# Attention over 128 graphs: scores of two items in one TensorE block, and another order of VectorE's work

**Profiler page.** How to read it: one execution, slowest core, us unless ns; L and a number is a source line. 1 busy time by engine, 2 the same in 40 slices (tenths; PEclk the granted TensorE clock), 3 DMA queues, 4 the chain that set the end, 5 groups by cost and what they waited for, 6 DMA issues and landing times.

```text
span 982.3 us, 27870 instructions
## 1 busy us (share of the span) xinstructions
PE 929.8 (95%) x10374; PEld 692.6 (71%) x10374; DVE 840.8 (86%) x1816; ACT 629.0 (64%) x1546; POOL 645.4 (66%) x1036
## 2 busy tenths in 40 slices
PE   1579999999999999999999999999999999999985
PEld 0357777777777777777777777777777777777763
DVE  3459999999898998989898998989898998989883
ACT  2357676666667676666667676666667676666661
POOL 2467767677676767677676767677676767677621
PEclk9699999999999999999999999999999999999997
DMA  6048988998999889898999989998998889888865
GB/s 163 16 73 159 180 172 153 173 179 170 162 175 176 167 160 176 163 175 166 184 157 170 179 170 163 164 185 163 163 176 176 167 160 176 175 162 166 158 117 125
DMA packets 460358, 157.48 MB, mean 160 GB/s; under 512 B 425872, under 2 KB 460176, under 8 KB 460224
## 3 DMA queue, kind: packets, MB, share of 16 engines
q1 hardware_dynamic: 458528, 154.33, 84.0%
q10 hardware_dynamic: 1600, 1.18, 0.4%
q0 software_dynamic: 96, 0.20, 0.1%
HBM read 29.82 MB, written 25.17 MB: 56 GB/s over the span
## 4 chain that ended last, share of the span: by engine, by line
PE 91%; DVE 1%; DMA 1%; POOL 1%; ACT 1%; issue 0%; SPq 0%; POOLq 0%; DVEq 0%; ACTq 0%
PE ps_proj L211 76%; PE ps_scores L604 8%; PE ps_ctx L648 2%; PE ps_ctx L650 2%; PE ps_ctx L652 2%; DMA c_turned<-c_half 1%; POOL resid L298 1%; DMA p_turned<-p_half 0%; ACT ps_scores L404 0%; DVE qk_lo L441 0%; DVE w_lo L428 0%; ACT h_rows L379 0%; DVE y_out L501 0%; POOL c_half L307 0%; DVE masked L466 0%
## 5 line engine op out<-in xcount | busy, mean ns | idle before, releaser
L211 PE MATMUL ps_proj<-h_turned,w_hi 128*128 128x256 f16 x2304 | 396.1, 275 | 13.2 <-DVE w_lo L428 11.3
L211 PE MATMUL ps_proj<-h_turned,w_lo 128*128 128x256 f16 x1152 | 315.6, 274 | 0.0
L370 ACT ACTIVATE qk_hi<-ps_proj,b_up 128x256 f16<-128x256 f32 x384 | 179.9, 470 | 164.5 <-PE ps_proj L211 164.4
L211 PEld LDWEIGHTS ps_proj<-h_turned,w_hi 128*128 128x128 f16 x2304 | 207.7, 98 | 50.3 <-issue 15.3
L441 DVE SCALAR_TENSOR_TENSOR qk_lo<-ps_proj,b_up,qk_hi 128x256 f16<-128x256 f32 x384 | 183.1, 477 | 64.0 <-ACT qk_hi L370 64.0
L404 ACT ACTIVATE ps_scores<-masked,neg_max 128x128 f32<-128x128 f32 x768 | 232.4, 358 | 3.2 <-DVE neg_max L472 3.0
L305 POOL CAST c_half<-context 128x384 f16<-128x384 f32 x128 | 64.6, 504 | 238.0 <-DVE context L509 238.0
L211 PE MATMUL ps_proj<-w_hi,h_turned 128*128 128x384 f16 x768 | 189.4, 329 | 10.7 <-DVE qk_lo L441 5.5
L211 PE MATMUL ps_proj<-w_hi,c_turned 128*128 128x384 f16 x768 | 190.2, 330 | 8.4 <-DMA c_turned<-c_half 8.4
L397 ACT ACTIVATE v_hi<-ps_proj 128x384 f16<-128x384 f32 x128 | 63.2, 494 | 131.4 <-PE ps_proj L211 131.4
L338 POOL TENSOR_TENSOR resid<-x_in,out_bias 128x384 f32<-128x384 f32 x124 | 123.7, 997 | 9.9
(11 more groups left out here) (61 smaller groups left out, 1616.3 us busy)
## 6 DMA issues: line engine op xcount, KB each, us to landing
x_in<-in_x_dram SPq DMA_DIRECT2D x64, 384.0 KB, 3.9
out_dram<-y_out SPq DMA_DIRECT2D x64, 384.0 KB, 3.0
adj_in<-in_adj_dram SPq DMA_DIRECT2D x64, 32.0 KB, 2.6
h_turned<-h_half SPq DMA_TRANSPOSE x128, 4.0
p_turned<-p_half SPq DMA_TRANSPOSE x128, 4.6
c_turned<-c_half SPq DMA_TRANSPOSE x128, 2.9
w_raw<-in_L_gnn_Wq_dram SPq DMA_DIRECT2D x1, 576.0 KB, 9.6
w_raw<-in_L_gnn_Wk_dram ACTq DMA_DIRECT2D x1, 576.0 KB, 11.1
```

The costliest lines, as they stand in the source:

```text
L211: last = nc.tensor.matmul(o, w, m, start=start and i == 0, stop=stop and i == len(pairs) - 1)
L370: nc.scalar.activation(qk_hi[:, parity, a, c, :], proj_bank(g, c)[:, 0:PAIR], ACT.Identity, bias=b_up[:, a, c:c + 1]).then_inc(s_chunk_hi[ ...
```

**Timings so far.**

| | before |
|---|---|
| time, median of 3 runs | 985.23 us (985.2 to 985.9) |
| the profiled execution's own time | 984.17 us |
| its span | 982.3 us |
| PE busy | 929.8 us, 95% |
| DVE busy | 840.8 us, 86% |
| ACT busy | 629.0 us, 64% |
| POOL busy | 645.4 us, 66% |
| DMA queue 1, share of 16 engines | 84.0% |
| chain that ended last, share by engine | PE 91%, every other engine 1% or less |
| granted TensorE clock, 60 us to 940 us | 1.00 |
| scores matmuls (L604) | 2304 of 64x128, 216 to 220 ns each |

**Reference program.**

```python
def reference(x, adj, Wq, bq, Wk, bk, Wv, bv, Wf, bf):       # x: (128, 128, 384), adj: (128, 128, 128) bool
    h = jnp.maximum(_layernorm(x, axis=-1), 0.0)
    q = _heads(h @ Wq + bq)                                 # 6 heads of 64
    k = _heads(h @ Wk + bk)
    v = _heads(h @ Wv + bv)
    scores = jnp.einsum('bhqd,bhkd->bhqk', q, k) / np.sqrt(64)
    bias = jnp.where(adj, 0.0, -9000000000000000.0)[:, None]
    probs = jax.nn.softmax(scores + bias, axis=-1)
    ctx = jnp.einsum('bhqk,bhkd->bhqd', probs, v)
    ctx = ctx.transpose(0, 2, 1, 3).reshape(b, s, H)
    return x + ctx @ Wf + bf
```

**Change tried.** TensorE runs the scores of both items of a pair one after the other, in the even slot, behind chunk 2 instead of behind chunk 0; an odd slot has no scores. The second of the two waits for the low half of the item that used the same PSUM buffer, the one before the pair. On VectorE an even slot now runs: chunk 0, low half of the probabilities, chunk 1, chunk 2, mask, row maximum. An odd slot keeps the order that every slot had: chunk 0, mask, chunk 1, row maximum, chunk 2, low half. No instruction is added or removed, and ScalarE, GpSimd and the DMA queues keep their order.

```diff
--- before.py
+++ after.py
@@ -442,6 +442,30 @@
                                                        b_up[:, a, c:c + 1], qk_hi[:, parity, a, c, :], ALU.add,
                                                        ALU.subtract).then_inc(s_chunk_lo[c], 1)
 
+                def mask_scores():
+                    if has(g):
+                        done(dve, s_scores, g)
+                        done(dve, s_mask, g)
+                        done(dve, s_exp, g - 2)
+                        nc.vector.scalar_tensor_tensor(masked[:, s % 2, :, :], scores[s % 2], score_scale,
+                                                       mask[:, at(s, 0), :].unsqueeze(1).broadcast_to([P, 2, C * S]),
+                                                       ALU.mult, ALU.add).then_inc(s_masked, 1)
+
+                def row_max():
+                    if has(g):
+                        done(dve, s_masked, g)
+                        nc.vector.tensor_reduce(neg_max[:, s % 2, :, :],
+                                                masked[:, s % 2, :, :].rearrange("p r (c k) -> p r c k", c=C),
+                                                AX_X, ALU.max, negate=True).then_inc(s_max, 1)
+
+                def low_half():
+                    p = g - SPLIT_BEHIND
+                    if has(p):
+                        ring = (s - SPLIT_BEHIND) % 2
+                        done(dve, s_p_hi, p)
+                        nc.vector.tensor_tensor(p_half[:, ring, 1, :].rearrange("p (r n) -> p r n", r=2), scores[ring],
+                                                p_half[:, ring, 0, :].rearrange("p (r n) -> p r n", r=2), ALU.subtract).then_inc(s_p_lo, 1)
+
                 m = g + STATS_AHEAD
                 if has(m):
                     i = at(s, STATS_AHEAD)
@@ -459,32 +483,25 @@
                                             ALU.mult, ALU.add)
                     nc.vector.tensor_scalar(neg_mean[:, i:i + 1], mean_var[:, i, 0:1], -1.0, None,
                                             ALU.mult).then_inc(s_stats, 1)
-                if has(g):
-                    done(dve, s_scores, g)
-                    done(dve, s_mask, g)
-                    done(dve, s_exp, g - 2)
-                    nc.vector.scalar_tensor_tensor(masked[:, s % 2, :, :], scores[s % 2], score_scale,
-                                                   mask[:, at(s, 0), :].unsqueeze(1).broadcast_to([P, 2, C * S]),
-                                                   ALU.mult, ALU.add).then_inc(s_masked, 1)
-                chunk(1)
-                if has(g):
-                    done(dve, s_masked, g)
-                    nc.vector.tensor_reduce(neg_max[:, s % 2, :, :],
-                                            masked[:, s % 2, :, :].rearrange("p r (c k) -> p r c k", c=C),
-                                            AX_X, ALU.max, negate=True).then_inc(s_max, 1)
+                if s % 2 == 0:
+                    low_half()
+                    chunk(1)
                 if g == FIRST + EARLY:
                     rest(2)
                     rest(1)
                     dve.wait_ge(s_bvwf, 1)
                     dve.wait_ge(s_bf, 16)
                     nc.vector.tensor_tensor(out_bias[:, :], ps_ctx[:, 0:H], bf_rows[:, :], ALU.add).then_inc(s_out_bias, 1)
-                chunk(2)
-                p = g - SPLIT_BEHIND
-                if has(p):
-                    ring = (s - SPLIT_BEHIND) % 2
-                    done(dve, s_p_hi, p)
-                    nc.vector.tensor_tensor(p_half[:, ring, 1, :].rearrange("p (r n) -> p r n", r=2), scores[ring],
-                                            p_half[:, ring, 0, :].rearrange("p (r n) -> p r n", r=2), ALU.subtract).then_inc(s_p_lo, 1)
+                if s % 2 == 0:
+                    chunk(2)
+                    mask_scores()
+                    row_max()
+                else:
+                    mask_scores()
+                    chunk(1)
+                    row_max()
+                    chunk(2)
+                    low_half()
                 if has(k):
                     done(dve, s_v_hi, k)
                     vi = k % V_RING
@@ -585,25 +602,23 @@
                     weights_ready(a)
                     split_matmuls(proj_bank(g, c)[:, 0:PAIR], pairs, True, True).then_inc(s_chunk[c], 1)
 
+                def pair_scores(s, half):
+                    cur, _ = pair_of(s, 0)
+                    tok = slice(half * S, (half + 1) * S)
+                    for c in range(C):
+                        for i, (q, kk) in enumerate(((qk_hi, qk_hi), (qk_lo, qk_hi), (qk_hi, qk_lo))):
+                            for r in range(2):
+                                rows = slice(r * D, (r + 1) * D)
+                                last = nc.tensor.matmul(scores[half][:, r, c * S:(c + 1) * S], q[rows, cur, 0, c, tok],
+                                                        kk[rows, cur, 1, c, tok], start=(i == 0), stop=(i == 2))
+                    last.then_inc(s_scores, 1)
+
                 if has(k):
                     if a == 0:
                         landed(pe, s_h_turned[at(s, PROJ_AHEAD)], k // 4)
                         landed(pe, s_h_turned[at(s, PROJ_AHEAD + 1)], k // 4)
                     done(pe, s_chunk_lo[2], k - 1)
                     chunk(0)
-                if has(g):
-                    cur, half = pair_of(s, 0)
-                    if half == 0:
-                        done(pe, s_chunk_lo[2], g + 1)
-                    done(pe, s_p_lo, g - 2)
-                    tok = slice(half * S, (half + 1) * S)
-                    for c in range(C):
-                        for i, (q, kk) in enumerate(((qk_hi, qk_hi), (qk_lo, qk_hi), (qk_hi, qk_lo))):
-                            for r in range(2):
-                                rows = slice(r * D, (r + 1) * D)
-                                last = nc.tensor.matmul(scores[s % 2][:, r, c * S:(c + 1) * S], q[rows, cur, 0, c, tok],
-                                                        kk[rows, cur, 1, c, tok], start=(i == 0), stop=(i == 2))
-                    last.then_inc(s_scores, 1)
                 if has(k):
                     done(pe, s_v_lo, k - 1)
                     chunk(1)
@@ -612,6 +627,12 @@
                     else:
                         done(pe, s_chunk_lo[1], k - 1)
                     chunk(2)
+                if has(g) and s % 2 == 0:
+                    done(pe, s_chunk_lo[2], g + 1)
+                    done(pe, s_p_lo, g - 2)
+                    pair_scores(s, 0)
+                    done(pe, s_p_lo, g - 1)
+                    pair_scores(s, 1)
                 if has(k):
                     done(pe, s_chunk_lo[0], k)
                     tok = slice(a * S, (a + 1) * S)
```

**Effect.** The kernel now needs 0.62% less time.

| | before | after |
|---|---|---|
| time, median of 6 runs each | 985.42 us | 979.14 us (977.72 to 981.67) |
| ratio, 95% interval | | 0.9938 (0.9925 to 0.9951) |
| span of the profiled execution | 982.3 us | 977.4 us |
| one pair of slots, mean over some 200 us or more of the steady part | 14.26 us | 14.15 us |

The kernel became 0.62% faster, 6.3 us. The pair of slots is measured in the trace by the distance between the same scores matmul in different pairs: before 206.77 us for 14.5 pairs (496.30 to 703.07), after 608.42 us for 43 pairs (201.79 to 810.21). 0.11 us a pair, 62 times, is 6.8 us.

What follows compares the result with a forecast made beforehand. TensorE bounded the steady part at 14.24 us a pair; saving 0.20 us allowed 14.04, but a VectorE and ScalarE loop held 14.14. So 0.10 us a pair, 62 pairs, 6 to 7 us: 978.5 us, range 972 to 988.

Steps and rivals of the forecast that it cites:

- The main cause: TensorE, around the 64-row scores matmuls: going in and out costs 0.20 us, saved once in a pair by one block.
- TensorE could run a pair in 14.04 us: TensorE, steady part: a pair of slots, 14.24 us before, could take 14.04 us with one switch fewer.
- second scores block's wait: TensorE, even slot: the low half comes at about the moment TensorE arrives, so little more is lost.
- forecast loop: VectorE and ScalarE alone, chunk 0 through row maximum and exponentials: odd slot 6.37 us, even 7.77 us, together 14.14 us.
- 0.07 us between row maximum and exponentials: Odd slot, ahead of ScalarE's exponentials: 0.07 us, one part of that slot's 6.37 us.
- The slower side: Loop longer by 0.2 us a pair, for instance by a late low half on TensorE: 992 us; chance of slower 0.23.

**Why the prediction was right.**

**The main cause.** Between 128-row matmuls and 64-row ones TensorE loses about 0.2 us, 0.09 to 0.10 us on the way in, as much on the way out, and 0.015 us in the first step of the block. Before, each slot had one scores block, so a pair of slots paid this twice; the change joins the two blocks and pays it once. The run that splits them again, with the second block behind the values and all else as changed, shows it: 986.16 us, against 985.4 us before and 979.14 us with the joined blocks. Its pair takes 14.26 us, as before the change. The forecast had this cause and its size, 0.20 us a pair. What the switch consists of stays open: 64-row matmuls here also run two at a time, and no run took the two apart.

**Why only half of it arrived.** TensorE could run a pair in 14.04 us, the forecast said, but a loop of waits among the engines would hold it at 14.14 us. Both numbers came out: 14.15 us measured after the change, and 14.05 us once the low half of the probabilities was ready earlier, in the run that took it ahead of chunk 0 in even slots (972.54 us). So 0.21 us was to be had in a pair, and 0.11 us arrived.

**Which loop held it: here the step named the wrong one, by 0.03 us.** The forecast put the limit on a loop of VectorE and ScalarE alone: low half, chunks 1 and 2, mask, row maximum, exponentials, and on to the next chunk 0. Of the second scores block's wait it said that little more would be lost by it. With the low half delayed by 0.43 us behind chunk 1, and VectorE's way from chunk 0 to the row maximum nearly as long (4.20 us for 4.16), the kernel took 1006.44 us and the pair grew by 0.43 us. The row maximum was then done 0.43 us before the exponentials, which waited for the copy of the values. The loop that held the pair thus goes through TensorE: low half, second scores block, values, the matmuls up to the next slot's values, ScalarE's copy of them, exponentials, chunk 0, low half, 14.15 us. The forecast loop is 14.12 us long: an extra VectorE operation of 0.20 us in even slots, placed where only this loop meets it, lengthened the pair by 0.17 us (990.08 us). One term of the forecast's sum, 0.07 us between row maximum and exponentials, stands in no row; after the change it is 0.04 us (516.28 to 516.32), twice in a pair. So the loop that sets the time had not been summed up, and that the forecast time came out even so is luck in part: the two loops happen to be almost equally long.

**The slower side.** The forecast named a late low half as the strongest way to a slower kernel, 992 us for 0.2 us a pair. The mechanism is real, and it is the very loop that sets the time: TensorE waits 0.085 us between the two blocks of the changed kernel, and with the low half 0.43 us later the pair was 0.43 us longer. Only its size was far smaller than the 0.2 us: without this wait the row maximum's loop would have held the pair at 14.12 us instead of 14.15.

**The change stands or falls as a whole.** The new VectorE order without the joined blocks took 997.71 us, since chunk 2 then comes 0.30 us later on TensorE and the new order puts mask and row maximum behind it. The joined blocks without the new order took 1373.42 us: the second block waits 3.6 us for the low half, and behind that stall the granted clock is 0.50 instead of 1.00. The order is no gain of its own; it is what lets the blocks be joined.

**What a change of height costs.** In the traces 0.09 to 0.10 us go at each change between 128 and 64 rows, and none between pairs of 64-row matmuls, which start 0.055 us apart, also across the two joined blocks when nothing is waited for. Changes of operands among 128-row matmuls cost nothing either: after the change the values start 0.11 us behind a 256-column matmul of an odd slot's chunk 2. The Trainium skill says in "TensorEngine Tiling (Array Packing)", Key Properties, that changing the tiling mode drains TensorE, while changing only the tile doesn't. The traces agree with that as to where time is lost; the drain itself no trace shows. In "TensorE: Matmul & The Clock Gate", Back-to-back issue gap, the Trainium skill gives N/2.4 + 2.5 ns for an isolated warm matmul, 56 ns at 128 columns, and about 81 ns for one in a stream in which each matmul has its weight load. Here each has its weight load, and a pair of them still starts every 0.055 us; the measurement decides.

**What to carry to other kernels.**

Count the changes between full-height and half-height matmuls, which here cost about 0.2 us for a way in and out, and put blocks of the same form side by side. Then write out every loop that the new order closes, by distances between starts, through TensorE too and not only through the other engines: in a pipeline with 95% on one engine the next loop can be 1% away and take half of the gain. A loop of the right length may still be the wrong one, so delay one of its links by a known amount and see whether all of it comes back.

**What was not expected of the hardware.**

- A wait of 0.085 us on TensorE doesn't show as idle. The busy time has modelled ends, a scores matmul of 0.22 us is followed by the next after 0.055 us, and the waits view of the kernel after puts 2.7 us on the low half in three places, while the gap stands in nearly every pair. Only the distance between starts shows it.
- A stall of 3.6 us in each pair cost 6.3 us: 3.70 us itself, and 2.62 us at the granted clock of 0.50 that followed it. In the run with the low half behind chunk 1, in which TensorE stood still for some 0.5 us in each pair, no such loss is seen: the granted clock stays 1.00, and delay and lengthening of the pair are both 0.43 us.
